# A row pipeline rebuilt: accumulating transfers for the block sum and the softplus sum, small normalisation steps moved from GpSimd to VectorE

### What is the reference?

```python
forget = sigmoid(ln(x) @ Wf + bf + 2.0)
in_gate = sigmoid(ln(x) @ Wi + bi)
delta = softplus(ln(x) @ Wd + bd) * 0.1
mag = sqrt(Ar**2 + Ai**2 + 1e-08)
scale = 0.95 * sigmoid(mag) / (mag + 1e-08)      # times Ar, Ai
inp = delta * in_gate * Bx                       # Bx, Ah: complex products
h = forget * Ah + inp                            # 16 times, from h = 0
x = x + h                                        # then x + ffn(ln(x))
```

### What was edited?

- The block sum x + h is no longer made by TensorE and copied by ScalarE: GpSimd issues transfers that add the two products onto the row in SBUF.
- The softplus sum (relu plus log) is no longer a VectorE addition, but a transfer, also issued by GpSimd, in two halves.
- GpSimd keeps the forget products and sums, takes over trace1 and det1 and makes the inverse roots by a power; the other small steps of normalisation and coefficients go to VectorE, interleaved with its chain.
- The gates are multiplied in 12 units (four batches, one gate each, in four banks) instead of 4 groups of all three gates; ScalarE's order is changed.

```diff
@@ gpsimd
+                    if has_last(r):
+                        for h in range(2):
+                            pool.wait_ge(chain, chain_at(r - 1, "matrix_part", h))
+                            nc.gpsimd.dma_start(x_last[:, h * HB:(h + 1) * HB, :], PAS[(m + 1) % 2][:, h * HB:(h + 1) * HB, :],
+                                                accum_op=ALU.add).then_inc(part_added[h], 16)
+                    if has_chain(r):
+                        for h in range(2):
+                            pool.wait_ge(soft_log[h], r + 1)
+                            nc.gpsimd.dma_start(SP[:, h * HB:(h + 1) * HB, :], RL[:, h * HB:(h + 1) * HB, :],
+                                                accum_op=ALU.add).then_inc(soft_ready[h], 16)
+                    if has_last(r):
+                        for h in range(2):
+                            pool.wait_ge(chain, chain_at(r - 1, "scalar_part", h))
+                            pool.wait_ge(part_added[h], 16 * r)
+                            nc.gpsimd.dma_start(x_last[:, h * HB:(h + 1) * HB, :], VV[:, h * HB:(h + 1) * HB, :],
+                                                accum_op=ALU.add).then_inc(x1_ready[h], 16)
...
+                        TT(FPROD[:, :, :], FG[:, :, 0:H], FG[:, :, H:C], ALU.mult).then_inc(forget_prod, 1)
+                        TT(FSUM[:, :, :], FG[:, :, 0:H], FG[:, :, H:C], ALU.add).then_inc(forget_sum, 1)
+                    if has_next(r):
+                        pool.wait_ge(var1_ready, r + 2)
+                        TT(rstd1[:, :], moment[0][5][:, :], minus_half[:, :], ALU.pow).then_inc(root1_ready, 1)
...
+                        TT(TR1[:, :, :], FSUM[:, :, :], cf(0), ALU.mult).then_inc(traces, 1)
...
+                        TT(DT1[:, :, :], FPROD[:, :, :], cf(3), ALU.mult).then_inc(traces, 1)
@@ vector
-                        at("softplus", lambda h: TT(full(SP, h), full(SP, h), full(RL, h), A))
-                        at("trace1", lambda h: TT(pair(TR1, h), pair(FSUM, h), cf(0), M))
-                        at("det1", lambda h: TT(pair(DT1, h), pair(FPROD, h), cf(3), M))
+                        STT(mag2[:, :], msq[:, 0:H], SPECTRAL_EPS, msq[:, H:2 * H], A, A).then_inc(mag2_ready, 1)
+                        norm_sums(0, stats1, norm1_step, base1)
+                        norm_parts(0, norm1_step, base1, LN1_EPS)
+                        norm_var(0, norm1_step, base1, var1_ready)
...
+                        at("gain", lambda h: STT(full(IG, h), full(SP, h), 0.1, full(IG, h), M, M), [0])
+                        norm_shift(0, rstd1, nmr1, norm1_step, base1, root1_ready, r + 2, norm1_ready)
...
+                        at("gain", lambda h: STT(full(IG, h), full(SP, h), 0.1, full(IG, h), M, M), [1])
...
+                        stats_last(0)
@@ scalar
                         lnx(0)
-                    gates(1)
+                        square("trace2_sq", TR4, TR2, "trace2")
+                        square("det4", DT4, DT2, "trace2")
+                        square("trace2_half_sq", HS2, TR2, "trace2", 0.5)
                         lnx(HB)
-                    gates(2)
+                        square("trace4_half_sq", HS4, TR4, "trace4", 0.5)
+                    gates(0, 9)
@@ tensor
-                            add_up(g % 2, g, x_of(m, -1), PAS[(m + 1) % 2], VV).then_inc(x1_sums, 1)
```

More of the change, by code:

```diff
@@ L27 @@
 CHAIN = [(name, part) for names, parts in (
-    (["b_straight"], [ALL]), (["b_cross"], [ALL]),
-    (["softplus"], [0, 1]), (["gain"], [0, 1]), (["trace1"], [ALL]), (["det1"], [ALL]),
-    (["inp"], [0, 1]), (["a_straight", "a_cross"], [0]), (["inp"], [2, 3]), (["a_straight", "a_cross"], [1]),
+    (["b_straight"], [ALL]), (["b_cross"], [ALL]), (["gain"], [0, 1]),
+    (["inp"], [0, 1]), (["inp"], [2, 3]), (["a_straight", "a_cross"], [0]), (["a_straight", "a_cross"], [1]),
     (["trace2"], [0, 1]), (["fah"], [0, 1]), (["trace4"], [0, 1]), (["n4"], [0, 1]), (["e1"], [ALL]), (["e2"], [0, 1]),
@@ L90, in metaformer @@
             FGS = [sb(f"forget{i}", [P, NB, C]) for i in range(2)]
-            IGS = [sb(f"in_gate{i}", [P, NB, C]) for i in range(2)]
+            IG = sb("in_gate", [P, NB, C])
             SP = sb("soft", [P, NB, C])
@@ L103, in metaformer @@
             stats2 = sb("stats_x1", [P, NB, 6])
[L104 to L107, removed]
+            moment = [[sb(f"{n}{i}", [P, NB]) for n in ("mean_dif", "square_sum", "mean_sum", "dif_sq", "var_half", "var")] for i in (1, 2)]
+            rstd1, nmr1, rstd2, nmr2 = [sb(n, [P, NB]) for n in ("rstd_x", "nmr_x", "rstd_x1", "nmr_x1")]
             E = sb("dft_row", [P, P])
@@ L111, in metaformer @@
             msq = sb("mag_sq", [P, 2 * H])
[L112 to L115, removed]
+            mag, mag2, log_mag2, mag_guess, guess_sq, mag_newton, inv_mag, mag_inv_mag, inv_mag_eps, scale, sig = [
+                sb(n, [P, H]) for n in ("mag", "mag2", "log_mag2", "mag_guess", "guess_sq", "mag_newton", "inv_mag", "mag_inv_mag",
+                                        "inv_mag_eps", "scale", "mag_sig")]
+            minus_half = sb("minus_half", [P, NB])
             coef = [sb(f"coef{i}", [P, 7, H]) for i in range(2)]
@@ L136, in metaformer @@
             var2_ready = sem("var2_ready")
-            log1_done = sem("log1_done")
-            log2_done = sem("log2_done")
+            root1_ready = sem("root1_ready")
+            root2_ready = sem("root2_ready")
             log_mag_done = sem("log_mag_done")
-            guess1_ready = sem("guess1_ready")
-            guess2_ready = sem("guess2_ready")
+            mag_exp_done = sem("mag_exp_done")
             norm1_ready = sem("norm1_ready")
             norm2_ready = sem("norm2_ready")
-            forget_pairs = sem("forget_pairs")
+            forget_prod = sem("forget_prod")
+            forget_sum = sem("forget_sum")
+            traces = sem("traces")
             coef_step = sem("coef_step")
@@ L151, in metaformer @@
             soft_exp = sem("soft_exp")
-            soft_ready = sem("soft_ready")
+            soft_log = [sem(f"soft_log{h}") for h in range(2)]
+            soft_ready = [sem(f"soft_ready{h}") for h in range(2)]
             chain = sem("chain")
@@ L157, in metaformer @@
             n_sums = sem("n_sums")
-            x1_sums = sem("x1_sums")
-            x1_copied = sem("x1_copied")
+            part_added = [sem(f"matrix_part_added{h}") for h in range(2)]
+            x1_ready = [sem(f"x1_ready{h}") for h in range(2)]
+            pool_step = sem("pool_step")
             lnx_ready = sem("lnx_ready")
@@ L170, in metaformer @@
             SETUP_STEPS, SETUP_LOADS = 4, 5
+            UNITS = 3 * NGRP
             block = ctx.enter_context(nc.Block())
@@ L289, in bx @@
                         elif has_last(r):
-                            pe.wait_ge(x1_copied, NGRP * (r - 1) + g + 3)
+                            pe.wait_ge(squares, square_at(r - 1, "scalar_coef", g))
                         pe.wait_ge(chain, chain_at(r, "b_cross", g // 2))
@@ L314, in add_gram, with gates @@
                         last.then_inc(gram_added, 1)
-                    def gates(g):
+                    def gates(first, end):
                         if not has_next(r):
                             return
[L320 to L325, removed]
+                        for u in range(first, end):
+                            g, k = divmod(u, 3)
+                            pe.wait_ge(xnt_ready, NGRP * (r + 1) + g + 1)
+                            if from_row(r, 0) or u >= 4:
+                                pe.wait_ge(gate_read, UNITS * (r + 1) + u - 3)
+                            for b in range(4):
+                                last = nc.tensor.matmul(psG[:, u % 4, b * C:(b + 1) * C], XNT[:, 4 * g + b, :], wg[:, k * C:(k + 1) * C],
+                                                        start=True, stop=True)
+                            last.then_inc(gate_sums, 1)
                     if has_chain(r):
@@ L346, in row @@
                         bx(3)
+                    gates(0, 3)
                     if has_chain(r):
@@ L484, in square, with gates @@
                         for h in range(2):
-                            act.wait_ge(chain, chain_at(r, after, h))
+                            if after in ("trace1", "det1"):
+                                act.wait_ge(traces, 2 * r + (1 if after == "trace1" else 2))
+                            else:
+                                act.wait_ge(chain, chain_at(r, after, h))
                             nc.scalar.activation(halves(dst, h), halves(src, h), ACT.Square, bias=bias).then_inc(squares, 1)
-                    def gates(g):
+                    def gates(first, end):
@@ L507, in mag_root @@
-                    def mag_root():
-                        if has_next(r):
-                            inverse_root(mag2, log_mag2, mag_guess, mag2_ready, r + 2, log_mag_done, mag_guess_ready)
+                        for u in range(first, end):
```

(153 more changed lines are left out.)

185 lines of the change are left out of this document (40 added, 145 removed).

### What did one profiled run look like?

How to read it: one execution, slowest core, us unless ns; L and a number is a source line. 1 busy time by engine, 2 the same in 40 slices (tenths; PEclk the granted TensorE clock), 3 DMA queues, 4 the chain that set the end, 5 groups by cost and what they waited for, 6 DMA issues and landing times. The chain is left out here.

```text
span 9296.1 us, 116170 instructions
## 1 busy us (share of the span) xinstructions
PE 7567.1 (81%) x27150; PEld 4438.2 (48%) x27150; DVE 7560.4 (81%) x13295; ACT 6090.9 (66%) x12788; POOL 4078.9 (44%) x6789
## 2 busy tenths in 40 slices
PE   6777787777787777887787877777877787999998
PEld 3444444444444444444444444444444444888887
DVE  6888888888888888888888888888888886666665
ACT  5766676666676666676666676666666665555554
POOL 4555555555555555555555555555555552000000
PEclk8998999999999999999999999999999998999999
DMA  1111111111111111111111111111111111888887
GB/s 37 33 39 39 38 34 38 33 39 38 39 34 38 34 38 38 39 34 38 34 38 39 39 34 37 35 38 39 39 34 34 38 38 46 189 204 200 202 198 169
DMA packets 901432, 562.74 MB, mean 61 GB/s; under 512 B 68176, under 2 KB 884304, under 8 KB 884304
## 3 DMA queue, kind: packets, MB, share of 16 engines
q1 hardware_dynamic: 900688, 554.81, 22.1%
HBM read 284.13 MB, written 270.53 MB: 60 GB/s over the span
## 5 line engine op out<-in xcount | busy, mean ns | idle before, releaser
L266 PE MATMUL ps_add<-prod_a,ident 128*128 128x512 f32 x3072 | 1698.1, 636 | 5.7 <-DVE inp_vec L710 5.7
L324 PE MATMUL ps_gate<-gate_w,xn_t 128*128 128x384 f32 x4096 | 1462.8, 501 | 107.6 <-ACT soft L498 107.6
L410 POOL TENSOR_TENSOR forget_prod<-forget 128x1024 f32<-128x1024 f32 x128 | 648.0, 5063 | 1889.5 <-ACT soft L498 1889.5
L338 PE MATMUL ps_turn<-ident,xn 128*128 128x128 f32 x2048 | 409.0, 335 | 1135.1 <-ACT xn L530 1120.4
L266 PE MATMUL ps_add<-prod_b,ident 128*128 128x512 f32 x2048 | 1135.5, 638 | 0.0
L324 PEld LDWEIGHTS ps_gate<-gate_w,xn_t 128*128 128x128 f32 x4096 | 772.6, 196 | 709.4 <-issue 308.3
L530 ACT ACTIVATE xn<-x_row,nmr_x,rstd_x 128x128 f32<-128x128 f32 x2048 | 831.4, 484 | 415.3 <-POOL nmr_x L402 415.3
L338 PEld LDWEIGHTS ps_turn<-ident,xn 128*128 128x128 f32 x2048 | 305.5, 174 | 1503.8 <-ACT xn L530 1291.0
L710 DVE TENSOR_TENSOR inp_vec<-ps_add,in_gate 128x512 f32<-128x512 f32 x512 | 340.7, 686 | 766.9 <-PE ps_add L266 766.9
L266 PEld LDWEIGHTS ps_add<-prod_a,ident 128*128 128x128 f32 x3072 | 597.1, 207 | 559.3 <-issue 537.2
L312 PE MATMUL ps_gram<-ln_x 128*128 128x129 f32 x4096 | 560.8, 293 | 329.4 <-ACT ln_x L537 329.4
(11 more groups left out here) (172 smaller groups left out, 17830.0 us busy)
## 6 DMA issues: line engine op xcount, KB each, us to landing
x_block<-x_dram SPq DMA_DIRECT2D x264, 512.0 KB, 5.8
x_row<-in_x_dram SPq DMA_DIRECT2D x256, 512.0 KB, 5.5
x_dram<-x_row SPq DMA_DIRECT2D x128, 1024.0 KB, 3.9
out_dram<-out_half SPq DMA_DIRECT2D x1024, 128.0 KB, 3.1
dft_row<-in_dft_dram SPq DMA_DIRECT2D x128, 64.0 KB, 6.0
norm_block<-norm_dram SPq DMA_DIRECT2D x132, 16.0 KB, 3.8
norm_dram<-rstd_x SPq DMA_DIRECT2D x128, 8.0 KB, 1.4
norm_dram<-nmr_x SPq DMA_DIRECT2D x128, 8.0 KB, 1.4
```

What stands on the lines that cost most here:

```text
L266: last = nc.tensor.matmul(psA[bank][:, :, :], ident[:, :], four(t, g), start=t is terms[0], stop=t is terms[-1])
L324: last = nc.tensor.matmul(psG[:, b, 0:3 * C], XNT[:, 4 * g + b, :], wg[:, :], start=True, stop=True)
L338: last = nc.tensor.transpose(psT[:, b, :], XN[:, 4 * g + b, :], ident[:, :])
L410: return TT(dst[:, :, :], FG[:, :, 0:H], FG[:, :, H:C], op)
```

### How fast was the old version?

| what | value |
|---|---|
| median of three runs | 9295.95 us |
| the profiled execution | 9297.92 us, span 9296.1 us |
| PE busy | 7567.1 us (81%) |
| VectorE (DVE) busy | 7560.4 us (81%) |
| ScalarE (ACT) busy | 6090.9 us (66%) |
| GpSimd (POOL) busy | 4078.9 us (44%) |
| VectorE busy from 1000 to 7600 us | 5665.60 of 6600 us |
| mean granted TensorE clock, 1000 to 7600 us | 0.91 of full speed |

### What happened to the run time?

Change in run time: +3.1%.

The changed kernel took 9584.12 us, the median of three runs (9578.06 to 9584.84), against 9295.95 us: a ratio of 1.0309, 95% interval 1.0286 to 1.0333. It is slower by 288 us.

The account below looks back on a forecast made before the run. VectorE was taken to set the first stage's pace at about 60.5 us a row; 6 us removed, 5 us added and changed waits make about 62 us, 190 us more over 128 rows: 9,480 us, between 9,050 and 9,880.

Parts of the forecast that it names:

- The forecast's sum: VectorE's row in the first stage: 6 us removed, 5 us given back, so it turns on waits; row about 62 us.
- Taking the additions and trace products off VectorE and adding 25 small operations gives back 5 of 6 us: VectorE's row: softplus sum (3.51 us) and two trace products (1.2 us each) go; about 25 operations at 0.2 us come.
- The normalisation is ready 16 us into the row, because the root stands behind issues and products: GpSimd's root, behind six transfer issues and two forget products, comes 16 us after the row's start, 4 us earlier than before.
- The gain starts 4 us later because the softplus halves must land: VectorE's gain: each accumulating softplus half takes 4 to 5 us to land, so the gain starts 4 us later.
- ScalarE's squares come behind the LayerNorm, which puts the fourth-order coefficient at 44 us and the row at 62 us: VectorE's fourth-order coefficient waits for ScalarE's squares of second and fourth traces: from 42 to 44 us into the row.
- TensorE's block sum bounded nothing: TensorE and ScalarE lose the block sum, which bounded nothing in the row; no gain was counted for it.
- The way to a faster kernel: the products run while VectorE waits: GpSimd's issues cost little; root after 12 us, waits 3 us a row shorter, kernel about 8,950 us; faster had 0.35.

### Why was the prediction right in direction and short by a third in size?

The forecast was 9,480 us in a range of 9,050 to 9,880; the kernel took 9584.12 us against 9295.95 us before. The main cause of the slowdown is that VectorE's operations with two inputs stand still under GpSimd's large products: 6.3 us a row against 2.0 us before, while VectorE's own work fell only by 2.0 us a row. With the forget product and forget sum on GpSimd cut to a sixteenth, the changed kernel took 9040.72 us, 544 us less and below the kernel before.

The direction came out right partly by luck. The forecast's sum put the loss into waits, and VectorE's waits did not grow (8.4 us a row against 8.5); the loss stands in stalls, which the sum held at nothing.

Why these products cost more than they did: before, GpSimd began them 1 to 2 us into the row, under VectorE's two large row products (GpSimd then did the waiting: the forget product took 5.00 us in one row and 5.57 us in the next, the forget sum of the same shape 2.36), and the sum ended about 9 us in. In the row that starts at 3994.11:

```profile
3995.82 5.00 POOL L410 TENSOR_TENSOR forget_prod<-forget 128x1024 f32<-128x1024 f32 x1 [15.11 <-ACT soft L498]
4000.78 2.36 POOL L410 TENSOR_TENSOR forget_sum<-forget 128x1024 f32<-128x1024 f32 x1
```

After, they wait for both row products and stand behind transfer issues, start 6.5 us in and end 12 us in, just where VectorE's new small operations are due. The chain is serial: small operations, variance, its inverse root on GpSimd, the shift made from the root, the second half of the gain (softplus times gate).

- *Taking the additions and trace products off VectorE and adding 25 small operations gives back 5 of 6 us.* This is the step that failed. The small operations start 0.1 us apart where nothing disturbs them and would have left a gain of 2 us. But three of them stood under GpSimd's products and took 6.3 us more a row; the forecast charged each 0.2 us and nothing for the engine that ran beside it. The time of 3.51 us that it took for the softplus sum already held such a stall: two halves of that shape take 2.4 us undisturbed. Moving GpSimd's root ahead of the products moved the stall instead of ending it (9524.18 us): the shift took 2.22 us and a gain 3.44 us, where 0.17 and 1.22 are usual.
- *The normalisation is ready 16 us into the row, because the root stands behind issues and products.* Right in size: the shift that follows the root starts at 16.8 us (17.1 on average). Its parts were others: the stall delays the variance, and the power that makes the root takes 3.87 us itself. With a product in place of the power the kernel took 9215.8 us, 368 us less. The queue is real, too: with two powers in place of the two products, the stall was gone and VectorE waited 5.3 us a row for the root; the kernel took 9395.27 us. So the products act twice, by stopping VectorE and by standing ahead of the root: the root moved ahead of them gives 60 us, powers in their place 189 us, both effects taken away 544 us.
- *The gain starts 4 us later because the softplus halves must land.* Wrong: it starts 1.6 us later (12.9 us into the row against 11.3 on average), and not for the transfer. The halves land 5.2 us after issue, but VectorE waited for one only once in 105 rows, since it stood in the small operation anyway; with the products cut to a sixteenth it waited in 30 of 111 rows for the first half, and 0.3 us a row on average for both. With the softplus sum back on VectorE the kernel took 9552.74 us.
- *ScalarE's squares come behind the LayerNorm, which puts the fourth-order coefficient at 44 us and the row at 62 us.* The place is right (44.3 us in the row read, 45.1 on average, and 17.8 us from there to the end), but partly by luck. VectorE does wait 3.4 us a row for squares, against 0.3 before, and with the squares moved ahead the kernel took 9447.53 us, so this order costs 137 us. But with this order kept and the two products cut to a sixteenth the coefficient starts at 40.7 us, earlier than in the kernel before (42.4): what the products do to the row put it at 44, and the squares only in part.
- *TensorE's block sum bounded nothing.* No run puts the block sum back alone, so this is not shown. VectorE's waits for TensorE did fall from 882.6 to 182.9 us between 1000 and 7600 us, but the root and the squares took their place.
- *The way to a faster kernel: the products run while VectorE waits.* It was the other way round: VectorE stood because they ran, 4.4 us a row in the first two small operations.

The stall has a rule in the Trainium skill. Its page "SBUF — State Buffer", section "Who interferes with whom", says that a VectorE instruction with two inputs in SBUF contends with a GpSimd instruction that reads SBUF; by its section "SBUF: two separate sides" the one that starts first has the shared ports for the whole instruction, and the other is fully blocked. The traces agree for the products: 4.54 us in place of 0.21 for two inputs behind the forget product, 0.21 where the small operation started first, and no loss for the statistics, which have one input.

What stays open is how the 544 us divide between the blocking and the queue, since each hides the other; and why an operation with two inputs passes freely beside a GpSimd power, which also reads SBUF: with powers in place of the products, one that began 0.29 us into a power took 0.21 us. The gains of the single runs cannot be added, since they lie on one chain. The regrouped gates and the block sum by transfers were not undone alone, so their share is not known; with the products cut, VectorE waited for a block-sum transfer 33 times, 43.8 us in all, which it never did with the products whole.

### What carries over to other kernels?

Before small steps are moved from one of these two engines to the other, lay the neighbour's large operations under them in the timeline: here a 0.2 us operation with two inputs cost what was left of two GpSimd operations, 4.5 us. Read busy time by the mean of each shape, for this stall counted as busy and no list of waits showed it. When one operation both stops its neighbour and stands ahead of something in a queue, undo both before judging either.

### What did the runs show of the hardware that was not expected?

- The waiting VectorE operation is not always next: at 4005.55 it began under the forget product and was let through only after the forget sum, which started later, had ended too. With the root moved ahead of the products, the shift got in between the two.
- A power on GpSimd of 16 values a partition takes 3.7 to 3.9 us, a product of the same operands 1.15 us. VectorE's gain of 1024 values, which began 0.15 us ahead of the power and ran on beside it, kept its 1.23 us.
- The accumulating transfers of 512 KB inside SBUF land 5.2 us (softplus), 6.0 and 9.4 us (block sum) after their issue, against 3.9 us for a plain 1 MB store. In the Trainium skill, the page "DMA: Bandwidth & Descriptors", section "Anatomy of one DMA — SWDGE (gpsimd) path", gives a fit of 2.0 us plus bytes over 436 thousand a microsecond, by which an estimate for this size would be 3.2 us; the accumulating transfers here take longer.
- Without the block sum TensorE stands idle 7.7 us ahead of its first sums of the row, and two passes of 512 columns then take 2.07 us in place of 1.02: the granted clock from 4002.5 to 4009 us is 0.55 of 2.4 GHz, so mostly the lower level of 1.2 GHz, where before, from 4000.1 to 4008 us and without such a pause, it was 1.00. Between 1000 and 7600 us the mean fell from 0.91 to 0.82, without a longer wait of VectorE for TensorE.
